# Another path for the last batch of a four-block transformer kernel: sums, maxima and norm products moved to VectorE, part of a projection moved ahead

### Which function is being tuned?

```python
x = x + cross_attention(layernorm(x), ctx)              # 16 heads of 16, context of 375 rows
x = x + bit_linear(silu(conv3(bit_linear(layernorm(x), w1))), w2)   # 256 -> 1024 -> 256, see below
x = x + tanh(concat([window_attention(ctx, q), q]) @ W_c.T)         # q = layernorm(x); window of +-16 rows
x = x + gate * expert(argmax(layernorm(x) @ Wr + br))   # 8 experts, 256 -> 1024 -> 256, gelu

def bit_linear(x, w):     # each row rounded to integers with its own scale, weights to -1, 0, 1
    s = 127.0 / clip(max(abs(x), axis=-1), 1e-5)
    return (clip(round(x * s), -128, 127) / s) @ weight_quant(w).T
```

### Which lines change?

For batch 7 alone (`LAST` falls from 8 to 7, `END` is 7):

- right product and both sums of the convolution run on VectorE; the left product stays on GpSimd. The second half of the right product has its own buffer.
- the maximum is taken in two halves, the first after the first half of the activation; scaling and rounding of the hidden values go in halves, and the projection back to 256 starts after the first half, into bank 0 of PSUM (`pC`) in place of `pZ`.
- the product (x - mean) * rstd of the last two norms runs on VectorE from mean and rstd; GpSimd no longer makes the product mean * rstd for them.
- of the three pairs of matmuls of the `W_c` projection the two that need only q run in a new stage `u_wx`, behind `u_sc`; `u_wc` adds the third. They use `pC`.

Beside that, waits that guarded `pZ` change for the batches near the end, and the statistics of x1 become a stage of their own at the start of the next round. A stage `w_fill` is defined and not called.

```diff
...
     FB = D
     NT = B * T
     NB = NT // 128 + NE - 1
-    LAST = 8
+    LAST = 7
+    END = B - 1
     SURE = -(-NT // 128)
     WIN = 16.0
     WN = 36
...
         amc = hb(128, T)
         cxT = [hb(128, DC, L) for i in range(2)]
         prod = hb(128, DC, L)
+        prod2 = prod.rearrange("p k l -> p (k l)")
         ew = [hb(128, DC, WC) for i in range(2)]
         Gs = [hb(128, DC, WC) for i in range(2)]
         V2 = [hb(WC, D) for i in range(2)]
...
         th = big[:, 2048:2048 + M0 * T].rearrange("p (m t) -> p m t", m=M0)
         hq = big[:, 3072:3072 + M0 * T // 2].bitcast(bf16).rearrange("p (m t) -> p m t", m=M0)
         right = big[:, 3072:3072 + M0 // 2 * T].rearrange("p (m t) -> p m t", t=T)
+        amc2 = prod2[:, 448:448 + T]
+        right2 = prod2[:, 0:M0 // 2 * T].rearrange("p (m t) -> p m t", t=T)
         stB = big[:, 1920:1920 + T]
         dg = big[0:T, 2944:2944 + T]
         dg2 = big[0:T, 3520:3520 + T]
...
         mx = ps[0:T, 0, 400:400 + NH]
         nr = ps[0:T, 0, 400 + NH:400 + 2 * NH]
         pE = [ps[:, 2, :], ps[:, 3, :]]
+        pC = ps[:, 0, :]
         pO = ps[:, 4, :]
         pOb = pO.bitcast(bf16)
         pX = ps[:, 5, :]
...
                 if b == 0:
                     pe.wait_ge(quant, 2)
                 pe.wait_ge(hq_ready, b + 1)
+                if b == END:
+                    pe.wait_ge(nm_ready, B)
                 for m in range(M0):
-                    last = mm(pZ[0:T, 0:D], hq[:, m, :], w2T[:, m, :], m == 0, m == M0 - 1)
+                    if b == END and m == M0 // 2:
+                        pe.wait_ge(hq_ready, b + 2)
+                    last = mm((pC if b == END else pZ)[0:T, 0:D], hq[:, m, :], w2T[:, m, :], m == 0, m == M0 - 1)
                 last.then_inc(f_ps, 1)
 
             @batch
             def u_xn2T(b):
 
                 pe.wait_ge(xn2_ready, b + 1)
-                pe.wait_ge(x2_ready, b + 1)
+                if b <= 6:
+                    pe.wait_ge(x2_ready, b + 1)
+                if b == B - 1:
+                    pe.wait_ge(hq_ready, 8)
                 for k in range(DC):
                     last = tr(pZ[:, T * k:T * k + T], xm[:, 128 * k:128 * k + 128], idf)
                 last.then_inc(xn2T_ps, 1)
...
                 tr(pZ[0:WC, 0:T], al[:, :], idf).then_inc(alT_ps, 1)
 
             @batch
+            def u_wx(b):
+
+                if b == END:
+                    pe.wait_ge(nm_ready, B)
+                    pe.wait_ge(xn2T_sb, b + 1)
+                    for k in range(DC):
+                        mm(pC[0:T, 0:D], xn2T[:, k, :], WcT[:, DC + k, :], k == 0, False)
+
+            @batch
             def u_wc(b):
 
                 pe.wait_ge(alT_sb, b + 1)
                 pe.wait_ge(V2_made, b + 1)
+                if b == END:
+                    mm(pC[0:T, 0:D], alT[:, :], V2[b % 2][:, :], False, True).then_inc(wc_ps, 1)
+                    return
                 mm(pZ[0:T, 0:D], alT[:, :], V2[b % 2][:, :], True, False)
                 for k in range(DC):
                     last = mm(pZ[0:T, 0:D], xn2T[:, k, :], WcT[:, DC + k, :], False, k == DC - 1)
...
             def u_xn3T(b):
 
                 pe.wait_ge(xn3_ready, b + 1)
-                if b <= 6:
+                if b <= 5:
                     pe.wait_ge(thx_ready, b + 2)
+                if b == 6:
+                    pe.wait_ge(alT_sb, 8)
                 if b == B - 1:
                     pe.wait_ge(lg_ready, 7)
                 for k in range(DC):
...
                 a_scores(i - 1, 2)
                 w_bo(i - 1)
                 u_sc(i - 4)
+                u_wx(i - 4)
                 p_G(i - 2)
                 a_scoresT(i - 2, 11)
                 a_scores(i - 1, 3)
...
             @batch
             def u_ln(b):
 
-                act.wait_ge(ln_rs[2], b + 1)
-                if b >= 1:
-                    act.wait_ge(xn2T_ps, b)
-                act.activation(xm[:, :], x2[:, :], ACT.Identity, bias=nmr[:, 2, b % 2:b % 2 + 1],
-                               scale=rstd[:, 2, b % 2:b % 2 + 1]).then_inc(xn2_ready, 1)
+                if b < END:
+                    act.wait_ge(ln_rs[2], b + 1)
+                    if b >= 1:
+                        act.wait_ge(xn2T_ps, b)
+                    act.activation(xm[:, :], x2[:, :], ACT.Identity, bias=nmr[:, 2, b % 2:b % 2 + 1],
+                                   scale=rstd[:, 2, b % 2:b % 2 + 1]).then_inc(xn2_ready, 1)
 
             @batch
             def u_xn2T(b):
...
                 act.wait_ge(wc_ps, b + 1)
                 if b >= 1:
                     act.wait_ge(x3_ready, b)
-                act.activation(thx[:, :], pZ[0:T, 0:D], ACT.Tanh).then_inc(thx_ready, 1)
+                act.activation(thx[:, :], (pC if b == END else pZ)[0:T, 0:D], ACT.Tanh).then_inc(thx_ready, 1)
 
             @batch
             def u_ln3(b):
 
-                act.wait_ge(ln_rs[3], b + 1)
-                act.activation(xall[:, b, 0:D], xall[:, b, D:2 * D], ACT.Identity, bias=nmr[:, 3, b % 2:b % 2 + 1],
-                               scale=rstd[:, 3, b % 2:b % 2 + 1]).then_inc(xn3_ready, 1)
+                if b < END:
+                    act.wait_ge(ln_rs[3], b + 1)
+                    act.activation(xall[:, b, 0:D], xall[:, b, D:2 * D], ACT.Identity, bias=nmr[:, 3, b % 2:b % 2 + 1],
+                                   scale=rstd[:, 3, b % 2:b % 2 + 1]).then_inc(xn3_ready, 1)
 
             @batch
             def u_rows(b):
...
                     pool.wait_ge(ones_made, 1)
                 s = slice(b % 2, b % 2 + 1)
                 pool.wait_ge(ln_stat[which], b + 1)
+                if b == END and which >= 2:
+                    pool.tensor_tensor(rstd[:, which, s], ve[:, which:which + 1], expo[0:T, :], ALU.pow).then_inc(ln_rs[which], 1)
+                    return
                 step(pool.tensor_tensor(rstd[:, which, s], ve[:, which:which + 1], expo[0:T, :], ALU.pow))
                 pool.tensor_scalar(nmr[:, which, s], mv[:, which, 0:1], rstd[:, which, s], -1.0, ALU.mult, ALU.mult)\
                     .then_inc(ln_rs[which], 1)
...
                 if b >= 2:
                     dve.wait_ge(x2_ready, b - 1)
                 tt(x1[b % 2][:, :], pX[0:T, 0:D], x0b[b % 2][:, :], ALU.add).then_inc(x1_done, 1)
+
+            @batch
+            def t_stats(b):
+
                 dve.wait_ge(x1_done, b + 1)
                 ln_stats(x1[b % 2][:, :], 1, b)
 
...
                     if b >= 1:
                         dve.wait_ge(f_ps, b)
                     if half:
-                        dve.wait_ge(taps_added, 2 * b + 1)
+                        dve.wait_ge(cu_made, b + 1)
                     ms = slice(half * M0 // 2, (half + 1) * M0 // 2)
-                    dve.tensor_tensor(right, hs[:, ms, 2:2 + T], cw[:, ms, 2:3].to_broadcast([128, M0 // 2, T]), ALU.mult)\
+                    dve.tensor_tensor((right, right2)[half], hs[:, ms, 2:2 + T], cw[:, ms, 2:3].to_broadcast([128, M0 // 2, T]), ALU.mult)\
                         .then_inc(right_made, 1)
 
             @batch
...
                     dve.wait_ge(tap_made, 2 * b + half + 1)
                     dve.wait_ge(right_made, 2 * b + half + 1)
                     ms = slice(half * M0 // 2, (half + 1) * M0 // 2)
-                    dve.tensor_tensor(th[:, ms, :], th[:, ms, :], right, ALU.add).then_inc(taps_added, 1)
+                    dve.tensor_tensor(th[:, ms, :], th[:, ms, :], (right, right2)[half], ALU.add).then_inc(taps_added, 1)
 
             @batch
             def t_conv(b, half):
...
                 dve.scalar_tensor_tensor(th[:, ms, :], th[:, ms, :], 1.0, yc[:, ms, :], ALU.add, ALU.mult).then_inc(g_made, 1)
 
             @batch
+            def t_amax0(b):
+
+                if b == END:
+                    dve.wait_ge(g_made, 2 * b + 1)
+                    dve.wait_ge(cu_made, b + 1)
+                    step(dve.tensor_reduce(amc2, th[:, 0:M0 // 2, :].rearrange("p m t -> p t m"), X, ALU.max, apply_absolute_value=True))
+
+            @batch
             def t_amax(b):
 
                 dve.wait_ge(g_made, 2 * b + 2)
                 if b >= 1:
                     dve.wait_ge(amcT_ps, b)
+                if b == END:
+                    step(dve.tensor_reduce(amc[:, :], th[:, M0 // 2:M0, :].rearrange("p m t -> p t m"), X, ALU.max,
+                                           apply_absolute_value=True))
+                    tt(amc[:, :], amc[:, :], amc2, ALU.max).then_inc(amc_ready, 1)
+                    return
                 dve.tensor_reduce(amc[:, :], th.rearrange("p m t -> p t m"), X, ALU.max, apply_absolute_value=True)\
                    .then_inc(amc_ready, 1)
 
...
             @batch
             def t_hq(b, part):
 
-                if part == 0:
+                if b == END:
+                    ms = slice(part * M0 // 2, (part + 1) * M0 // 2)
+                    if part == 0:
+                        dve.wait_ge(dg2_ps, b + 1)
+                        dve.wait_ge(f_ps, b)
```

(36 more changed lines are left out.)

### Where does the old version spend its time?

The page is one execution under the profiler, slowest core; times in us unless marked ns, Lnnn a source line. Parts: engine busy times, 40 slices in busy tenths (PEclk is TensorE's granted clock), DMA queues, the critical chain, the costliest instruction groups (busy, mean ns, idle before and its releaser), DMA issues.

```text
span 409.7 us, 8312 instructions
## 1 busy us (share of the span) xinstructions
PE 335.8 (82%) x2744; PEld 253.4 (62%) x2744; DVE 237.0 (58%) x567; ACT 201.8 (49%) x543; POOL 194.5 (47%) x244
## 2 busy tenths in 40 slices
PE   6727598898999897999897888455477999999993
PEld 2414475675866665867676566343342999899882
DVE  3355826468889687798687783936147523223220
ACT  2411666867786686677787367141110523323320
POOL 5312634378495684684964628381013224324322
PEclk9566969989999899899999899855558999999997
DMA  8953382653847548457376203993601211111111
GB/s 245 319 123 89 91 192 67 157 111 86 191 139 175 123 133 198 92 155 199 64 202 159 104 25 109 376 380 107 206 22 29 76 40 32 58 47 38 53 48 40
DMA packets 36695, 52.25 MB, mean 128 GB/s; under 512 B 10495, under 2 KB 28744, under 8 KB 36390
## 3 DMA queue, kind: packets, MB, share of 16 engines
q1 hardware_dynamic: 28716, 34.78, 32.8%
q10 hardware_dynamic: 6288, 12.33, 9.1%
q0 software_dynamic: 1648, 4.59, 3.7%
HBM read 42.81 MB, written 9.31 MB: 127 GB/s over the span
## 4 chain that ended last, share of the span: by engine, by line
PE 50%; DVE 14%; DMA 12%; SPq 8%; POOL 6%; issue 6%; ACT 2%; POOLq 0%; DVEq 0%; ACTq 0%
PE ps L591 48%; DVE ps L1758 4%; DMA W<-d_q 4%; SPq L508 4%; DMA d_k<-W 3%; DMA d_q<-hold 2%; DMA W<-d_delta 2%; SPq L518 2%; PE ps L595 2%; SPq L489 1%; DVE W L1871 1%; POOL W L1518 1%; DVE hold L1655 1%; POOL W L1508 1%; DMA hold<-d_x,hold 1%
## 5 line engine op out<-in xcount | busy, mean ns | idle before, releaser
L591 PE MATMUL ps<-W 125*32 125x112 f32 (+2 forms) x1280 | 94.2, 273 | 29.6 <-DMA W<-d_q 12.1
L591 PEld LDWEIGHTS ps<-W 125*32 125x32 f32 (+2 forms) x1280 | 63.7, 128 | 55.6 <-issue 20.6
L1758 DVE TENSOR_REDUCE ps<-ps 112x2 f32<-112x750 f32 x64 | 60.5, 946 | 37.3 <-PE ps L591 36.2
L1225 ACT ACTIVATE W<-ps 125x448 f32<-125x448 f32 x96 | 50.3, 548 | 22.5 <-PE ps L591 21.7
L591 PE MATMUL ps<-hold,proj 128*128 128x128 f32 (+2 forms) x288 | 53.9, 336 | 2.5 <-ACT W L1153 2.0
L1399 ACT ACTIVATE hold<-ps,consts 128x128 f32<-128x128 f32 x88 | 25.0, 369 | 49.5 <-PE ps L591 49.5
L591 PEld LDWEIGHTS ps<-hold,proj 128*128 128x128 f32 x288 | 39.9, 199 | 10.5 <-issue 2.9
L1635 POOL DMA_INDIRECT out_x<-hold x11 | 16.3, 1480 | 56.3 <-DVE hold L2076 56.3
L1042 ACT ACTIVATE hold<-ps 128x224 f32<-128x224 f32 (+5 forms) x72 | 25.3, 354 | 32.9 <-PE ps L591 19.7
L1535 POOL TENSOR_TENSOR rstd<-ve,expo 112x1 f32<-112x1 f32 x24 | 15.0, 627 | 55.6 <-DVE ve L1658 55.6
L591 PE MATMUL ps<-W,hold 128*128 x176 | 40.9, 386 | 0.0
(11 more groups left out here) (168 smaller groups left out, 557.8 us busy)
## 6 DMA issues: line engine op xcount, KB each, us to landing
W<-in_L_ffn_W SPq DMA_DIRECT2D x10, 1024.0 KB, 12.4
W<-in_L_ffn_W ACTq DMA_DIRECT2D x6, 1024.0 KB, 5.2
d_k<-W SPq DMA_DIRECT2D x16, 281.2 KB, 3.6
W<-d_k SPq DMA_DIRECT2D x16, 281.2 KB
hold<-in_ctxT SPq DMA_DIRECT2D x8, 375.0 KB, 3.9
W<-d_k SPq DMA_DIRECT2D x16, 187.5 KB
W<-d_q SPq DMA_DIRECT2D x48, 56.0 KB, 3.1
d_x<-hold ACTq DMA_DIRECT2D x8, 224.0 KB, 2.9
```

Of the source, the lines that this page charges most:

```text
L591: return pe.matmul(o, lhsT=l, rhs=r, start=start, stop=stop, skip_group_check=True)
L1225: act.activation(pexp[g % 2][0:LT, t, :], pE[n % 2][0:LT, 0:HG * T], ACT.Exp).then_inc(exp_done, 1)
L1758: dve.tensor_reduce(mx[:, 2 * i:2 * i + 2], pS[0:T, :, 0:L], X, ALU.max).then_inc(mx_done, 1)
```

### How fast was the old version?

| | |
|---|---|
| time, median of 3 runs | 411.93 us (411.84 to 413.6) |
| profiled execution: its time, its span | 411.66 us, 409.7 us |
| busy over the span: PE, DVE, ACT, POOL | 335.8, 237.0, 201.8, 194.5 us |
| granted TensorE clock 240 to 262 us, 262 to 280, 280 to 288, 288 to 306, 306 to 330 | 1.00, 0.51, 0.50, 0.50, 0.92 |
| PE busy in the same stretches | 15.40 of 22, 11.19 of 18, 2.86 of 8, 11.28 of 18, 21.03 of 24 us |
| batch 7, convolution: first product starts, last sum ends (POOL) | 268.04, 276.58 us |
| batch 7: the maximum over the 1024 hidden values (DVE) | 277.88 us, taking about 1.6 us |
| batch 7: the eight matmuls of the projection back to 256 (PE) | 1.95 us from 283.85 us |

### What did the forecast say?

Bound in the drain by batch 7 alone: short steps and waits between engines, PE at half clock. Terms 0.3 + 0.85 + 0.5 + 0.1 + 1.65 = 3.4 us; 411.93 - 3.4 gives 408.5 us, range 407.0 to 410.6.

### Did it help?

New time over old: 0.9893, so faster.

| | before | changed |
|---|---|---|
| median of 20 executions each, taken together | 414.53 us (409.63 to 418.49) | 412.51 us (406.22 to 415.82) |
| ratio to the kernel before | | 0.9893 (95% interval 0.9862 to 0.9925) |
| span of the profiled execution | 409.7 us | 412.4 us |

The ratio is worked out from the executions within 1.5% of the fastest of each kernel, which for the changed kernel are only 9 of its 20, and this is why it is lower than the quotient of the two medians (0.995). It means 4.4 us of 411.93 us less (3.1 to 5.7), a little over 1%. Over all 20 executions of each kernel the medians differ by 2.0 us and the means by 2.5 us.

The account below looks back on a forecast made before the run.

Parts of the forecast that it names:

- Projection: Drain of batch 7: 2.05 us of matmuls move to PE's 1.71 us idle; older router 0.4 us later; 1.65 us gained.
- Halves: Scaling and rounding, batch 7: matmuls start after about 0.9 us, second half hides behind the first four; 0.85 us gained.
- Convolution and maximum: Batch 7: five operations, VectorE about 0.6 us each, GpSimd about 1; maximum about 0.7 us earlier, 0.3 us counted.
- Norm products: Third block's norm: one VectorE pass of about 0.41 us, 0.5 us gained; router's norm, ahead of picking, 0.1 us.
- Clock: Experts' work: full clock back 8 us later, 4 us lost, about 412.5 us; chances 0.14 within 0.5%, 0.04 slower.

Follow-up runs that it names:

- the repetition: The changed kernel once more, nothing edited, against the kernel before: ratio 0.9864 (0.9799 to 0.9929).

### Why was the prediction right?

The forecast was 3.4 us less by adding up four pieces of the last batch's way through the pipeline's end. Measured were 4.4 us less (3.1 to 5.7; ratio 0.9893), inside the range that was stated, and the stretch that the change touches, cut out of the traces between two events that both kernels have, shrank from 40.62 to 37.48 us: 3.14 us, to the hundredth in two executions of the changed kernel (and 40.62 and 40.61 in two of the kernel before). **The main cause is the early projection.** Two of the three matmul pairs of the third block's projection for the last batch, about 2 us, left the chain for a place where TensorE had idled 1.71 us. Put back alone they lengthen that stretch from 37.48 to 39.49 us; done alone in the kernel before they shorten it from 40.62 to 38.65 us, and the measured time by 2.5 us (0.9 to 4.0).

| piece of the sum | forecast, us | from the traces, us |
|---|---|---|
| sums and maximum on VectorE, up to the maxima's transpose | 0.3 | 0.04 (0.07 when put back alone) |
| scaling and rounding in halves, up to the block's output | 0.85 | 0.61 |
| norm product on VectorE, third block, up to its transpose | 0.5 | 0.54 |
| projection moved ahead, up to tanh | 1.65 | 2.00 (2.01 put back alone, 1.97 alone) |
| norm product on VectorE, router, up to the counts | 0.1 | -0.05 |
| sum | 3.4 | 3.14 |

That the sums agree so well is in part luck: three terms were too large, by 0.65 us together, and two too small, by 0.39 us.

Point by point:

- *Projection.* It was said that the moved matmuls would hold up an older batch's router by about 0.4 us. They don't: that router started 3.76 us behind the transpose before and 3.75 us with 2.03 us of matmuls between. The rows show the scores' four matmuls and the next ones overlapping (the scores start at 293.28 and take 0.96 us, the projection starts at 294.05), so the moved work was through just as the router's input was ready. The term was 0.35 us too small.
- *Halves.* The start of the matmuls was taken as 0.9 us behind the first scaling; it was 1.11 us (0.62 for half of the scaling, 0.39 for half of the rounding, and the waits between), since half an operation costs more than half its time: rounding all took 0.63 us, rounding half takes 0.39. The eight matmuls then took 2.06 us, not 1.95. The term was 0.24 us too large.
- *Convolution and maximum.* It was said that an earlier maximum would be worth 0.3 of its 0.7 us, since the maxima's transpose also hangs on batch 6's projection. It does: it waits for ScalarE's copy of an older batch's transpose out of the same bank, and TensorE idles 0.54 us ahead of it in the kernel before, in the changed one and with the convolution put back alike. What failed is the size: 0.04 us. In the kernel before, maximum and copy were ready within 0.02 us of each other (279.55 and 279.57 us), so an earlier maximum could gain nothing without an earlier copy. And the way to that copy gained at one place what it lost at another: a ScalarE copy for batch 6 no longer waits behind the activation of GpSimd's sum (TensorE idles 0.35 us and not 1.41), but batch 6's attention weights now wait behind the sums on VectorE (2.74 us and not 1.71). Even the maximum itself ended only 0.2 us earlier, not 0.7, because VectorE reached the second half's sums only at 278.07 us, behind an older batch's router that it had to wait for, and then had eight operations in a row, up to 283.55 us; before, GpSimd had done the sums beside it. (VectorE also took over six operations of the convolution, not five.)
- *Norm products.* 3.10 us from the output's addition to the transpose became 2.56: 0.54 us, as forecast. The router's norm gave nothing to the end: from tanh to the addition of the expert counts 8.76 us before, 8.81 after. The 2.4 us of picks for the first seven batches now follow the norm instead of filling the wait ahead of it, and TensorE's counting waits for them, as said.
- *Clock.* The stated way to lose the gain was a later return of the full clock. It came back no later than before (about 309.6 against 310.0 us, and 1.7 against 3.1 us behind the end of the stretch). But in both traces of the changed kernel it fell to half again for some 3.5 us at the start of the experts: 16 matmuls took 2.9 us in place of 2.0, and from the addition of the counts to the end it was 104.4 us in place of 102.8. That would take back half of the gain. Six other traces do not show it at that place: the kernel before twice, and one each with the projection put back, the projection alone, the convolution put back, and eight more matmuls whose results nobody reads, ahead of the experts (102.7 to 102.9 us each). In two of these six the clock did fall, some 7 us earlier, among such unread matmuls: 18 of them took 5.6 to 5.7 us and not 4.0, and the gathered rows were transposed at most 0.3 us later (10.0 and 10.1 us behind the end of the stretch, 9.8 to 9.9 with the gap open and no fall there). Whether the shorter chain makes the costly place more frequent was not settled, and how often it costs 1.6 us is open.

The measured 4.4 us is above the 3.1 us of the traces, which is the lower bound of its interval. It rests on a part of the executions. The means of all of them differ by 2.5 us (20 of each kernel) and by 3.8 us in the repetition (10 against 25), on both sides of 3.1 us. The stretch ahead of the change differs by up to 7 us between the traces (266.3 to 273.1 us), also between kernels whose work is the same up to there. So 3.1 us is the better measure of the gain, and the rest is most likely selection and scatter, which is argued from these numbers and not shown.

The Trainium skill, page "TensorE: Matmul & The Clock Gate", Part 1, says that the gate knows a half-rate and a full-rate state (a third comes only with three or more busy cores of a die) and that the same kernel can meet it in another phase from run to run. These traces agree: windows of one microsecond stand at 0.50 or 1.00 but for those with a change in them, and in three traces whose programs are the same up to there (the changed kernel twice, and once with more unread matmuls further on) the full clock came back 1.7, 1.7 and 2.3 us behind the first addition of the counts. The Trainium skill, page "GPSIMD Engine Reference", § 8 (Key points), says that GpSimd shares its SBUF interfaces with VectorE and contends with VectorE's instructions on two SBUF inputs. The trace agrees: where the first half's sum on VectorE (274.88 us) ran beside the left product on GpSimd (274.38 to 275.32 us) it took 0.92 us, and the second half's, alone, 0.63 us.

### What carries over to other kernels?

When a pipeline drains, cut the drain out of the trace between two events that both kernels have: here it repeats to 0.01 us, while whole executions differ by several microseconds. Look there for work on the chain that needs only inputs which are ready earlier, and for an idle stretch of the same engine to put it in; that gave 2.0 us, more than everything else together. Before a stage is made faster on another engine, look at what releases its consumer, and at what stands ahead of it and behind it in the new engine's order: six operations moved and one halved, for 0.04 us.

### What did the runs show of the hardware?

- In four of eight traces the granted clock fell to 0.50 again for about 3.5 us between routing and experts. They are the four in which PE had idled 1.72 to 2.13 us ahead of the matmuls that use the counts; in the other four it was 0.94 to 1.55 us. This pause was the longer the sooner the full clock had come back (0.9 to 1.7 us behind the first addition of the counts in the four, 2.0 to 3.3 us in the others), since eight unread matmuls ahead of it were then through sooner. In two of the four the fall came as the pause ended, in the two of the changed kernel 7.6 us later and 2 us behind another pause of 1.3 us. That is what eight traces show together; that the pause causes the fall is not shown. What a fall costs depends on the place: 1.6 us among the experts' matmuls, at most 0.2 us among the unread ones.
- A sum of 128x448 elements on GpSimd takes 1.13 us (1.32 where it ran beside a VectorE operation) where VectorE takes 0.63. The left product, 0.94 us on GpSimd, took 1.37 us beside VectorE's right product.
- Halves of a VectorE operation from 128x896 to 128x448 cost 0.62 and 0.61 us against 1.09 (scaling, one input in PSUM), and 0.39 and 0.39 against 0.63 (rounding): 0.14 and 0.15 us more.
